# Keys and queries placed by batch through device memory, later weight loads, and router logits made by token tiles

**Profiler page.** One profiled execution on the slowest core, in us unless ns is written; L12 is line 12 of the kernel. 1 busy time (PEld: TensorE's weight loads), 2 busy tenths in 40 slices (PEclk: granted clock), 3 DMA queues, 4 the chain that ended last, 5 costly groups with the idle time before them and its releaser, 6 DMA issues.

```text
span 515.6 us, 8045 instructions
## 1 busy us (share of the span) xinstructions
PE 466.6 (90%) x2319; PEld 310.1 (60%) x2319; DVE 277.3 (54%) x893; ACT 182.9 (35%) x423; POOL 221.4 (43%) x210
## 2 busy tenths in 40 slices
PE   1991899999999999999999999999989999999950
PEld 1360576666666666666666666666656546788830
DVE  8596345545545545545455545544346658635536
ACT  3650122223334324334334434335344552224420
POOL 5003452756455454555455555444320001776550
PEclk9996799999999999999999999999998999999995
DMA  8889996465552444542435522322236220433227
GB/s 225 270 205 165 228 268 190 58 155 148 150 149 40 133 85 110 148 138 42 141 47 145 141 40 34 42 32 24 22 71 227 81 82 11 110 99 100 75 79 244
DMA packets 33047, 61.27 MB, mean 119 GB/s; under 512 B 7632, under 2 KB 22352, under 8 KB 32944
## 3 DMA queue, kind: packets, MB, share of 16 engines
q1 hardware_dynamic: 19792, 42.12, 27.9%
q0 software_dynamic: 12736, 18.39, 18.4%
q10 hardware_dynamic: 480, 0.26, 0.2%
HBM read 42.38 MB, written 14.17 MB: 110 GB/s over the span
## 4 chain that ended last, share of the span: by engine, by line
PE 84%; DVE 10%; DMA 3%; issue 1%; ACT 1%; POOL 0%; SPq 0%; POOLq 0%; DVEq 0%
PE ps L1428 28%; PE ps L1448 16%; PE ps L1439 4%; PE ps L1500 4%; PE ps L1308 4%; PE ps L1467 4%; PE ps L1488 3%; PE ps L1549 3%; PE ps L1415 2%; PE ps L1322 2%; DMA xg<-m0x,m0ids 2%; PE ps L1232 2%; PE ps L1259 1%; DVE work L975 1%; PE ps L1620 1%; PE ps L1543 1%
## 5 line engine op out<-in xcount | busy, mean ns | idle before, releaser
L1428 PE MATMUL ps<-m0wug,xgT 128*128 x376 | 160.4, 549 | 0.7 <-ACT xgT L650 0.7
L619 POOL DMA_INDIRECT m0y<-vf,m0dest x47 | 78.9, 1678 | 122.0 <-DVE vf L1072 104.7
L1079 DVE CUSTOM_DVE_ANT_0 xT<-ps,mask_qk 128x128 f32<-128x128 f32 (+3 forms) x128 | 62.2, 486 | 84.8 <-PE ps L1467 84.8
L758 ACT ACTIVATE pT<-ps 128x512 f32<-128x512 f32 (+3 forms) x128 | 56.1, 442 | 124.4 <-PE ps L1488 124.3
L1428 PEld LDWEIGHTS ps<-m0wug,xgT 128*128 128x128 f32 x376 | 66.3, 193 | 40.2 <-issue 39.5
L1448 PE MATMUL ps<-m0wd,hT 112*128 x376 | 90.1, 382 | 0.0
L1448 PEld LDWEIGHTS ps<-m0wd,hT 112*128 112x128 f32 x376 | 69.0, 190 | 13.5 <-issue 5.1
L587 POOL DMA_INDIRECT xg<-m0x,m0ids x47 | 46.3, 984 | 64.7 <-DVE m0ids L984 34.3
L592 POOL DMA_INDIRECT m0w_row<-m0w,m0w_at x47 | 44.9, 956 | 16.4 <-issue 12.8
L587 POOL DMA_INDIRECT later<-m1x,m1ids x23 | 21.8, 950 | 60.7 <-DVE m1ids L984 54.0
L1072 DVE TENSOR_SCALAR vf<-ps,m0w_row 128x256 f32<-128x256 f32 x47 | 22.7, 484 | 44.4 <-PE ps L1448 44.4
(11 more groups left out here) (250 smaller groups left out, 643.3 us busy)
## 6 DMA issues: line engine op xcount, KB each, us to landing
m0wug<-in_wug SPq DMA_DIRECT2D x16, 896.0 KB
m0wd<-in_wd SPq DMA_DIRECT2D x16, 448.0 KB
qa<-q_parts SPq DMA_DIRECT2D x24, 128.0 KB, 3.4
m0wug<-in_wug SPq DMA_DIRECT2D x1, 2048.0 KB, 10.3
pT<-m1y SPq DMA_DIRECT2D x8, 256.0 KB, 4.8
acc<-in_x SPq DMA_DIRECT2D x2, 512.0 KB, 4.2
qa<-kup SPq DMA_DIRECT2D x2, 512.0 KB, 6.8
m0x<-xn SPq DMA_DIRECT2D x1, 1024.0 KB, 7.5
```

The costliest lines, as they stand in the source:

```text
L619: pool.indirect_dma_start(out=m.y_dram, out_offset=to, in_=ysb[:, n % YBUF, :], in_offset=None, compute_op=ALU.add).then_inc(m.y_out[0], 16)
L758: nc.scalar.activation(pT[:, kb % 2, j, kb * P:S], ps[:, 1 + n % 2, kb * P:S], ACT.Exp).then_inc(p_sb, 1)
L1079: nc.vector.tensor_tensor_reduce(xT[:, 0, 0:L], ps[:, 0, 0:L], mask_qk[:, S - L:S], 1.0, NEG, ALU.add, ALU.max, rowmax[:, g, i:i + 1]).the ...
L1428: last = mm_(ps[:, bank, 0:m.H], xgT[:, t % 2, c, :], m.wug[:, bass.ds(slot, 1), c, part, :].rearrange("p a n -> p (a n)"), start=c == 0, ...
```

**Old kernel.**

- time, median of 3: 516.65 us (516.45 to 518.15)
- profiled execution, its own time: 517.38 us
- its span: 515.6 us
- TensorE busy: 466.6 us (90%)
- VectorE, GpSimd, ScalarE busy: 54%, 43%, 35%
- DMA, mean over the span: 119 GB/s, 61.27 MB
- TensorE's share of the chain that ended last: 84%

**Task.**

```python
def _L0_attn_ref(xn, Wq, Wk, Wv, Wo):      # 16 heads of 16, 4 key heads, causal softmax
    scores = einsum('bqkgd,bskd->bkgqs', q, k) * 16 ** -0.5
    out = einsum('bkgqs,bskd->bqkgd', softmax(where(causal, min, scores)), v)
    return out.reshape(B, S, 256) @ Wo
def _L0_ffn_ref(xn, W_up, W_gate, W_down, gate_inp):   # 16 experts, 4 per token, hidden 448
    topv, topi = top_k(xf @ gate_inp.T, 4);  w = softmax(topv)
    return sum over the chosen e of w_e * (silu(xf @ W_gate[e].T) * (xf @ W_up[e].T)) @ W_down[e].T
# layer 1: linear attention with elu + 1; 8 experts, 2 per token, hidden 128, and a shared expert
x  = x + _L0_attn_ref(norm(x), ...) + _L0_ffn_ref(norm(x), ...)
x  = x + _L1_attn_ref(norm(x), ...) + _L1_ffn_ref(norm(x), ...)
```

**Patch.** Each router's logits are made with the tokens' tiles as the stationary operand, so that they come out by tokens, without a copy and a turn. Keys and queries go through device memory, each batch by itself: batch 0's keys and the first half of its queries are placed ahead of the loop, the others after its first two gathered tiles are turned, as is the third expert's load. The loads of four later weights stand behind the sixth expert's. One-hot rows are made in one instruction in place of eight. The small table `one_at` is made by GpSimd. An expert without tokens counts one tile. TensorE runs 60 dummy matmuls ahead of the first transposes and 75 ahead of the loop.

```diff
-            def place_queries(pair):
-                for r, w in ((0, 0), (1, 0), (2, 1)):
-                    at = 32 * (pair % 4)
-                    sp.dma_start(qa[32 * r:32 * r + 32, pair, :].bitcast(F32), q_parts[at:at + 32, pair // 4, w, :].bitcast(F32)
-                                 ).then_inc(q_in[0 if pair < 2 else 1], 16)
+                    if e == m.ring + 2:
+                        for dst, name in ((wo0, "wo0"), (wq1[:], "wq1"), (wkv1[:], "wkv1"), (wo1[:], "wo1")):
+                            sp.dma_start(dst, a[name].rearrange(chunked, p=P)).then_inc(w_in1, 16)
+            def keep_queries(i):
+                mm, b = divmod(i, NB)
+                sp.wait_ge(lo_ready, NB + i + 1)
+                sp.dma_start(q_dram[mm, :, :, b * S:(b + 1) * S].rearrange("w p n -> p w n"),
+                             q_parts[:, mm, :, b * S:(b + 1) * S].bitcast(F32)).then_inc(q_kept, 16)
+            def place_queries(mm, b):
+                tokens = slice(b * S, (b + 1) * S)
                 for r, w in ((0, 0), (1, 0), (2, 1)):
+                    sp.dma_start(qa[32 * r:32 * r + 32, 4 * mm:4 * mm + 4, tokens].bitcast(F32),
+                                 q_dram[mm, w, :, tokens].rearrange("(pair d) n -> d pair n", d=32)
+                                 ).then_inc(q_in[0 if mm == 0 and b == 0 else 1], 16)
+            def keep_keys(b): ...
+            def place_keys(b): ...
             load_expert(m0, 0, 0)
             store_xn(m0, 0)
-            for e in range(1, m0.ring):
-                sp.wait_ge(m0.w_loaded, 32 * e)
-                load_expert(m0, e, e)
-            sp.wait_ge(lo_ready, NB)
-            sp.dma_start(keys_dram.rearrange("w p n -> p w n"), k_parts[0:KV * HD].bitcast(F32)).then_inc(keys_in, 16)
+            sp.wait_ge(m0.w_loaded, 32)
+            load_expert(m0, 1, 1)
+            for b in range(NB):
+                keep_keys(b)
             sp.wait_ge(ka_ones, KV)
             sp.wait_ge(zeros_in, 32)
+            place_keys(0)
+            keep_queries(0)
+            sp.wait_ge(q_kept, 16)
+            place_queries(0, 0)
-            (all keys placed; place_queries(0) and (1))
             sp.wait_ge(m0.weighed, 1)
             (the routing weights stored)
+            sp.wait_ge(m0.x_ps, 2)
+            sp.wait_ge(m0.w_loaded, 64)
+            load_expert(m0, 2, 2)
             (the residual copied to m0.y_dram)
-            sp.wait_ge(m0.x_ps, 2)
-            (place_queries(2) to (7), then the loads of wo0, wq1, wkv1, wo1)
+            for i in range(1, 2 * CC):
+                keep_queries(i)
+            sp.wait_ge(q_kept, 64)
+            place_queries(1, 0)
+            place_keys(1)
+            for mm in range(CC):
+                place_queries(mm, 1)
             other_experts(m0)
...
-                for t in range(NT):
-                    last = nc.vector.tensor_scalar(m.hot_row[:, w, t, :], iota_b[:], row_of[:, t:t + 1], None, ALU.is_equal)
-                last.then_inc(m.hot_ready, 1)
+                nc.vector.tensor_tensor(m.hot_row[:, w], row_of.unsqueeze(2).to_broadcast([P, NT, P]),
+                                        iota_p[:].unsqueeze(1).to_broadcast([P, NT, P]), ALU.is_equal).then_inc(m.hot_ready, 1)
...
-                link(nc.vector.tensor_copy(m.cnt[:, 1, :], m.cnti[:, 1, :]))
+                link(nc.vector.tensor_scalar(m.cnt[:, 1, :], m.cnti[:, 1, :], 1.0, None, ALU.max))
...
             def logits(m, n, half):
-                for c in range(CC):
-                    last = mm_(ps[0:m.E, LOGITS_BANKS[n][half], :], m.gate[:, c, :], xT[:, c, half * S:(half + 1) * S],
-                               start=c == 0, stop=c == CC - 1)
-                last.then_inc(turned_ps, 1)
-            def turn_logits(m, n):   (a copy to SBUF by ScalarE and VectorE, then eight transposes)
+                for t in range(half * TPS, (half + 1) * TPS):
+                    for c in range(CC):
+                        last = mm_(ps[:, 4, t * m.E:(t + 1) * m.E], xT[:, c, t * P:(t + 1) * P], m.gate[:, c, :],
+                                   start=c == 0, stop=c == CC - 1)
+                if half:
+                    last.then_inc(m.lg_ps, 1)
...
+            pe.wait_ge(const, 1)
+            keep_running(60, 7)
             pe.wait_ge(const, N_CONST)
             transpose_x(0, 0)
...
             place_ids(m0, 3)
+            keep_running(75, 7)
             pe.wait_ge(m0.ids_ready, 1)
             pe.wait_ge(m0.tab_ready, 1)
```

More of the change, by code:

```diff
@@ L188, in build @@
         iota_p = sb("iota_p", [P, P])
-        iota_b = sb("iota_b", [P, P], BF16)
         place = sb("place", [P, 4, NT])
@@ L228, in build @@
         nmax = sb("nmax_sb", [16, 2, 2, P], F32R)
-        one_at = sb("one_at", [P, 3, 4])
+        one_at = sb("one_at", [P, 2])
         minus = sb("minus", [P, 2, P], F32R)
@@ L268, in build @@
         flat_end = 6 * m0.H
-        turned = flat[0:16, 0:NTOK]
         sh_th, sh_ga = (flat[:, flat_end - n * BANK:flat_end - (n - 1) * BANK] for n in (2, 1))
@@ L366, in build @@
         xT_act, xT_dve = sem("xT_act"), sem("xT_dve")
-        turned_ps, turned_act, turned_dve = sem("turned_ps"), sem("turned_act"), sem("turned_dve")
         q_ps, k_ps = sem("q_ps"), sem("k_ps")
@@ L370, in build @@
         v_ps, v_sb = sem("v_ps"), sem("v_sb")
-        ones_ready = sem("ones_ready")
+        ones_ready, ones_c = sem("ones_ready"), sem("ones_c")
         cleared, minus_ready, ka_ones, kup_ones = sem("cleared"), sem("minus_ready"), sem("ka_ones"), sem("kup_ones")
         zeros_in = sem("zeros_in")
-        low_ps, keys_in = sem("low_ps"), sem("keys_in")
+        low_ps, keys_in = sem("low_ps"), [sem(f"keys_in{b}") for b in range(NB)]
         KEYS_IN = 16 * (1 + 3 + 3)
@@ L379, in build @@
         q_in = [sem(f"q_in{i}") for i in range(2)]
-        Q_IN = (96, 3 * 96)
+        Q_IN = (48, 3 * 48)
+        q_kept = sem("q_kept")
+        q_dram = nc.dram_tensor("queries", [CC, 2, P, NTOK], F32, kind="Internal").ap()
         s_ps, s_read = sem("s_ps"), sem("s_read")
@@ L417, in build @@
         K1_BANKS = (4, 5, 0, 5, 0, 3, 1, 2)
-        LOGITS_BANKS = ((5, 6), (1, 2))
         FEATURES = ([("q", 0), ("q", 1)] + [("k", t) for t in range(TPS)] + [("q", 2), ("q", 3)]
@@ L471, in other_experts, with keep_keys, place_keys @@
                     load_expert(m, e, e % m.ring)
-            def place_queries(pair):
-                for r, w in ((0, 0), (1, 0), (2, 1)):
-                    at = 32 * (pair % 4)
-                    sp.dma_start(qa[32 * r:32 * r + 32, pair, :].bitcast(F32), q_parts[at:at + 32, pair // 4, w, :].bitcast(F32)
-                                 ).then_inc(q_in[0 if pair < 2 else 1], 16)
+                    if e == m.ring + 2:
[8 more added lines that the diff above has]
+                tokens = slice(b * S, (b + 1) * S)
+                for r, w in ((0, 0), (1, 0), (2, 1)):
+                    sp.dma_start(qa[32 * r:32 * r + 32, 4 * mm:4 * mm + 4, tokens].bitcast(F32),
+                                 q_dram[mm, w, :, tokens].rearrange("(pair d) n -> d pair n", d=32)
+                                 ).then_inc(q_in[0 if mm == 0 and b == 0 else 1], 16)
+            def keep_keys(b):
+                tokens = slice(b * S, (b + 1) * S)
+                sp.wait_ge(lo_ready, b + 1)
+                sp.dma_start(keys_dram[:, :, tokens].rearrange("w p n -> p w n"), k_parts[0:KV * HD, :, tokens].bitcast(F32)
+                             ).then_inc(keys_in[b], 16)
+            def place_keys(b):
+                tokens = slice(b * S, (b + 1) * S)
+                sp.wait_ge(keys_in[b], 16)
+                for keys, at in ((ka, 0), (kup, HD)):
+                    for r, w in ((0, 0), (1, 1), (2, 0)):
+                        sp.dma_start(keys[32 * r + at:32 * r + at + HD, :, tokens].bitcast(F32),
+                                     keys_dram[w, :, tokens].rearrange("(h d) n -> d h n", d=HD)).then_inc(keys_in[b], 16)
             sp.wait_ge(cleared, 1)
@@ L534, in _ @@
         def _(pool):
-            pool.iota(one_at[:, 0, :], [[-1, 2], [-2, 2]], base=-96, channel_multiplier=1,
-                      allow_small_or_imprecise_dtypes=True).then_inc(pool_c, 1)
             pool.memset(kup[:].bitcast(F32), 0.0).then_inc(cleared, 1)
@@ L543, in _ @@
             pool.memset(same_head[:], 1.0).then_inc(pool_c, 1)
+            pool.memset(one_at[:], 0.0).then_inc(ones_c, 1)
             pool.iota(tokid[:], [[P, NT]], base=0, channel_multiplier=1,
@@ L553, in _ @@
                           allow_small_or_imprecise_dtypes=True).then_inc(const, 1)
-            pool.wait_ge(pool_c, 6)
+            pool.wait_ge(pool_c, 5)
             pool.affine_select(out=ident[:], in_=ident[:], compare_op=ALU.not_equal, fill=1.0, base=0,
                                pattern=[[-1, P]], channel_multiplier=1).then_inc(pool_c, 1)
+            for w in range(2):
+                pool.wait_ge(ones_c, w + 1)
```

(41 more changed lines are left out.)

**Effect.** About level: a run takes 0.46% less time than it did.

The changed kernel took 515.5 us (median of 20 runs, 510.74 to 523.4), the kernel before 517.15 us beside it (median of 20, 513.9 to 520.58). The ratio is 0.9954 (95% interval 0.9934 to 0.9975), about 2.4 us less where over 10 us was forecast. It leaves out the five executions of the changed kernel that lie over 1.5% above its fastest, while the medians of all 20 differ by 1.65 us.

The account below looks back on a forecast made before the run. It took TensorE's expert loop as the bound, so its start and first tiles count: 516.65 - 4.0 - 3.6 - 2.7 - 0.6 = 505.75 us, given as 506.3 for small new waits, range 502.5 to 510.5.

Parts of the forecast that it names:

- Time won there should reach the end whole: Expert loop, TensorE almost always busy from about 60 us: time won at its start and first tiles should reach the end whole.
- its way to slower: Third expert lands after its first tile is due, or placements hold up the fourth; TensorE stalls over 11 us, about 519 us; chance 0.03.
- Routing 4.0 us earlier: Routing chain before the loop: logits 2.3 us less, faster TensorE at the transposes 0.7, four comparisons 1.0; ids 4.0 us earlier.
- Gather and table 3.6 us: Between ids and loop: first gather lands in 3 to 4 us instead of 8.33, tile table bounds next; 3.6 us less.
- A warm start 2.7 us: Loop's first two tiles: 75 dummies fill the idle wait that had halved the granted clock; 2.7 us less.
- Second layer 0.6 us: Second layer's router: its logits in the new form give 0.6 us.

**Why the prediction was wrong.**

The direction was right and the size was not: 10.3 us less were forecast and 2.4 us were measured (ratio 0.9954, interval 0.9934 to 0.9975). The main cause is in two parts, both shown by runs that take them away: the transfers held back from before the loop came down on its first tiles and made a new stall, and the granted clock, which the dummies were to keep up, fell twice. The rest is terms of the sum that were taken too large.

- **"Time won there should reach the end whole": this step failed.** The loop did start 3.95 us earlier (46.87 us against 50.82), but the profiled execution took 321.0 us from the first tile's turning to the last, against 313.2 us before. Between 52 and 102 us the third expert, the stores of the queries, batch 1's keys and queries and the fourth to sixth experts' loads went out. Two accumulating scatters, which add a tile's result to the output in device memory, took 9.51 and 12.49 us. GpSimd waited 25.4 us for its scatters instead of 8.8, the gathers behind them came late, and TensorE lost 4.4 us from 80 to 120 us. With the old transfers put back there was no stall, but the loop started at 51.6 us and the time was 517.9 us. With batch 1's copies and the late weights moved behind the seventh and tenth experts' loads the loop took 313.4 us and the kernel 512.7 us (ratio 0.9911). The prediction had named this danger as its way to slower, but only as the experts' weights coming late, and for those TensorE waited only 0.3 us between 60 and 125 us. It was the chain of scatters, one waiting for the other, that gave way first. (Its 519 us for that case need a stall of 12.7 us on top of 506.3, where it says over 11.)
- **Routing 4.0 us earlier: mis-sized, 1.45 us.** The instruction that makes the ids of the rows to gather started at 40.52 us instead of 41.97. The faster transposes for which 0.7 us were counted came true: the logits began 0.82 us earlier, at 13.27 us. The short products took 4.34 us, not 3.5. Behind them the granted clock fell to 1.2 GHz from about 16 to 23 us, so the key projection took 6.27 us where its records were busy for 3.6 us before. The products that rank the tokens within their experts stand behind it on TensorE, and of the 2.3 us won at the logits 0.9 us were left there. With the old wide logits back, and the 60 dummies kept, the clock stayed full there and the ids came 1.1 us earlier still. One comparison of 1,024 elements took 1.22 to 1.24 us, not 1.15, so the four of them gave 0.66 us, not 1.0.
- **Gather and table 3.6 us: mis-sized, 2.5 us.** The first gather did leave the chain (the first four landed in 2.7 us, by the median, where 3 to 4 us were expected), and the table did become the bound. What was missing are the 1.67 us between the table's last write and the first turning, which the late gather had hidden before; by the code TensorE reads the table's entries into registers there.
- **A warm start 2.7 us: failed, 0 us.** The row cited for a halved clock shows 0.69, the mean of a window in which it fell; over the first tile, from 44 to 54 us, it was 0.50 before. But the 75 dummies ended at 44.3 us, TensorE then idled for 2.56 us, the clock fell, and the first gate product took 3.35 us as before. With 120 dummies the clock stayed full and it took 1.77 us, though the kernel, with the stall still in it, took 516.85 us.
- **Second layer 0.6 us: won on TensorE, and lost again to the clock.** In the changed kernel the short products took 3.47 us there, against 3.53 and 0.59 us for the wide ones and their turning before. But the granted clock fell between 400 and 426 us in four of the five profiled kernels with the short products, and in none of the three with the wide ones; behind the logits four records took 3.50 us in the changed kernel and 1.82 us in the one that had no fall. From the last tile's turning to the end of the span lie 149.8 us in that one, 150.8 to 154.0 us in the four with a fall, and 150.7 to 151.6 us with the wide form, so a gain of 0.6 us hardly shows.

With all three losses taken away together (transfers spread, old logits, 120 dummies) the kernel took 509.22 us (ratio 0.9843, interval 0.9813 to 0.9873), 8.0 us below the 517.23 us of before beside it. Of the forecast's 10.3 us, then, the spread brings about 2.2 us beyond what the change gave (0.9954 to 0.9911, two ratios whose intervals just overlap), the clock findings another 3.5 us (512.7 to 509.22 us), and some 2 us were terms taken too large.

The Trainium skill, "TensorE: Matmul & The Clock Gate", section "Why this matters for your kernels", warns of gaps between bursts of matmuls that bring the clock back to its lower level. The trace agrees at the loop's start: after 2.56 us without work the clock fell, and after 0.60 us, with 120 dummies, it did not. The fall at 16 us came without such a gap: TensorE was busy 2.00 of 2.00 us from 14 to 16 us. That the logits' form brought it on is shown by putting the wide form back; what in the form does so is not shown.

The Trainium skill, "DMA: Bandwidth & Descriptors", section "Queues, rings and completion order", says that each DMA engine takes turns, packet by packet, between the queues that have work. By that rule a scatter takes longer whenever SyncE's queue is full. The durations agree (9.51 and 12.49 us at a DMA share near 0.9; GpSimd's longest wait fell to 5.0 us once the transfers were spread), but no run here isolates the turns themselves.

**What to carry to other kernels.**

A transfer held back from a stage that waits for data has to go somewhere: before counting the gain, look at what it will run beside, and above all at chains of small DMAs in which each waits for the last. Spread it by its need, behind later loads. Count dummy matmuls up to the first real product, register reads included. And count a product that is cheap in columns also by what its form does to the clock of the work behind it.

**What the runs showed of the hardware.**

- The granted clock can fall while TensorE is busy without a break: from 1.00 in the window from 14 to 16 us to 0.54 and 0.50 in the next two, behind 32 records that each stream 16 columns over a fresh 128 x 128 operand.
- At the program's start a shown clock of 1.00 went with slower records. Before, the 16 turnings at 10.44 us took 3.65 us and the first logits 4.63 us; in the second layer eight turnings took 0.87 us and the logits 3.53 us, with the same clock shown. With 60 dummies ahead the 16 turnings took 2.61 us. Part of the first may be waiting for input.
- Accumulating scatters of 128 rows took up to 12.49 us beside 2.3 MB of copies and an expert's load. The kernel's time spread from 510.74 to 523.4 us (20 runs; before 513.9 to 520.58). With the copies moved out it lay between 512.07 and 512.97 us, but in 4 runs only, so that the stall causes the spread is not shown.
